# Early fusion on one core: rows sorted by expert, eight phases instead of one loop over pairs

### Which function is being tuned?

```python
h = concat([tok(x), txt], axis=1)                       # 64 x 165 x 256
h = h + latent_attention(layernorm(h), ...)             # q = x W_q; k, v rebuilt from 64 latents; decay; 16 heads of 16
h = h + ffn(layernorm(h), ...)
def ffn(src):
    xn = layer_norm(src, ln1_w, ln1_b)
    x = src + moa(xn)
    return x + moe_ffn(layer_norm(x, ln2_w, ln2_b))
def moa(x):
    gates = topk_gates(x @ gate_w, 2)                   # two of 8 are not zero
    q = (einsum('bsd,edh->bseh', x, q_w) + q_b) * 128 ** -0.5
    k, v = x @ k_w + k_b, x @ v_w + v_b                 # shared by the experts
    scores = einsum('bqeh,bkh->beqk', q, k) + relative_positions(q, rel_table)
    ctx = einsum('beqk,bkh->bqeh', softmax(scores), v)
    return einsum('bqeh,ehd,bqe->bqd', ctx, o_w, gates) + gates @ o_b
def moe_ffn(x):
    gates = topk_gates(x @ gate_w, 2)                   # two of 16 are not zero
    h = relu(einsum('bsd,edh->bseh', x, w1) + b1)
    return einsum('bseh,ehd,bse->bsd', h, w2, gates) + gates @ b2
```

### Which lines change?

The program is cut into eight phases with a barrier after each. (0) Patches and set-up. (1) Latent attention of all pairs, unrolled in Python without a hardware loop, with projections, output, norms, keys, values and gate logits as side jobs at fixed places between the heads; what later phases need goes to DRAM. (2) VectorE finds the two best of 8 experts for each of 10,560 rows and counts a place for each of the 21,120 (row, expert) choices, sorted by expert, each expert padded to whole tiles of 128; GpSimd scatters the rows to these places with 192 indirect transfers of 110 rows; 172 tiles then go through the query weights of their own expert. (3) The attention of two queries per row, pair by pair: six indirect gathers bring a pair's queries, six indirect scatters take its contexts back to the sorted places. (4) 172 tiles through the output weights. (5) 192 indirect gathers, combining by gate, norm, and logits of the feed-forward gates. (6) The same choosing and 192 scatters for 16 experts, then 180 tiles through both feed-forward weights. (7) 192 gathers and the sum.

```diff
-            def expert_up(m, e):
-
-                if e == 0:
-                    wait_all(pe, (fgT_ready, m * 2 + 2))
-                else:
-                    wait_all(pe, (relu_ready, m * EF + e))
-                for k in range(HALF):
-                    mm(HB[:, 0:PAIR], w1[:, e, k, :], x2T[:, k, :], start=k == 0, stop=k == 1)
-                if e:
-                    wait_all(pe, (gated_ready, m * EF + e))
-                mm(GB[:, 0:PAIR], pick[:, e, :], partsT[:, :], start=True, stop=True).then_inc(up_done, 1)
...
-            def expert_down(m, e):
-                if e == 0:
-                    into_tiles(True, False, lambda j: gatesT_f[:, j * TT:(j + 1) * TT], b2[:, :], True)
-                pe.wait_ge(gated_ready, at(pe, m * EF + e + 1))
-                into_tiles(False, e == EF - 1, lambda j: hg[:, e % 2, j * TT:(j + 1) * TT], w2[:, e, :], False).then_inc(down_done, 1)
-
...
-            with pe.Fori(0, pairs - 2) as n:
-                latent_attention(n + 1, n)
-                mixture_of_attention(n + 1, n, True)
-            latent_attention(pairs - 1, pairs - 2)
-            mixture_of_attention(pairs - 1, pairs - 2, False)
...
+def tiles_of(tokens, experts):
+    return (2 * tokens + experts * 127) // 128
...
+        def end_phase():
+
+            nc.clear_and_free_semaphores(list(held))
+            held.clear()
+            nc.all_engine_barrier()
...
+        SIDE_JOBS = {0: (("keys", -2, "a"), ("logits", -2, "v")), 1: (("values", -2, "v"),), 2: (("rest", -2, "v"),),
+                     3: (("xa0", 1, "a"),), 4: (("xa1", 1, "a"),), 5: (("q0", 1, "a"),), 6: (("div1", -1, "v"),),
+                     7: (("q1", 1, "a"),), 8: (("out01", -1, "v"),), 9: (("out2", -1, "v"),), 10: (("lat", 1, "a"),),
+                     11: (("k0", 1, "a"), ("k1", 1, "a")), 12: (("k2", 1, "a"), ("k3", 1, "a")),
+                     13: (("vmain", 1, "a"), ("vrem", 1, "v")), 14: (("div0", 0, "v"), ("x10", -1, "a")), 15: (("x11", -1, "a"),)}
+        job_no, job_turn, jobs_at = {}, {}, {}
...
+                    for n in range(-1, pairs + 2):
+                        for s in range(STEPS):
+                            u = n * STEPS + s
+                            if 0 <= u < UNITS:
+                                scores(u)
+                            if u >= 5 and u % 2 and (u - 5) // 2 < UNITS // 2:
+                                tran_rem((u - 5) // 2)
+                            if 0 <= u - 3 < UNITS:
+                                tran_main(u - 3)
+                            if u >= 8 and u % 4 == 0 and (u - 8) // 4 < UNITS // 4:
+                                group_values((u - 8) // 4)
+                            for what, k in jobs_at.get((n, s), ()):
...
+                link(nc.vector.tensor_reduce(best[k][:, :], value[:, :, :], AX.X, ALU.max))
...
+            nc.vector.tensor_tensor(as_rows(5), full(2), full(3), ALU.add).then_inc(sync["hot"], 1)
...
+                link(nc.vector.tensor_tensor_scan(many[0][:, c:d], w["ones"][0:TT, 0:d - c], banks_of[3 + i][0:TT, 0:d - c],
+                                                  0.0 if i == 0 else many[0][:, c - 1:c], ALU.mult, ALU.add))
...
+                nc.vector.tensor_copy(pos[k][:, :], two[3][:, :]).then_inc(sync["placed"], 1)
...
+        def count_rows(pe, E, hot, sync, banks_of):
+
+            cols = TILES * E
+            pe.wait_ge(sync["hot"], 1)
+            for i, c in enumerate(range(0, cols, 512)):
+                d = min(c + 512, cols)
+                nc.tensor.matmul(banks_of[i][0:TT, 0:d - c], below[:, :], hot[:, c:d], start=True, stop=True)
+                last = nc.tensor.matmul(banks_of[3 + i][0:TT, 0:d - c], ones[0:TT, 0:TT], hot[:, c:d], start=True, stop=True)
+            last.then_inc(sync["counted"], 1)
...
+                        for p in range(pairs):
+                            pool.wait_ge(xr_in[p % 4], 16 * (p // 4 + 1))
+                            for j in range(3):
+                                for k in range(2):
+                                    nc.gpsimd.indirect_dma_start(xs_dram[:, :], bass.IndirectOffsetOnAxis(ap=pos_a[k][:, 3 * p + j:3 * p + j + 1], axis=0),
+                                                                 xr[p % 4][:, j, :], None).then_inc(xr_out[p % 4], 16)
...
+                                pe.wait_ge(xt_in[i % 4], 16 * (i // 4 + 1))
+                                if i >= 2:
+                                    pe.wait_ge(x1t_act, i - 1)
+                                    pe.wait_ge(x1t_dve, i - 1)
+                                nc.tensor.transpose(banks[i % 2][:, 0:128], xt[i % 4][:, 0:128], ident[:])
+                                nc.tensor.transpose(banks[2 + i % 2][:, 0:128], xt[i % 4][:, 128:256], ident[:]).then_inc(xt_turned, 1)
+                            if i:
+                                k = i - 1
+                                e = pe.value_load(of_a[0:1, k:k + 1], min_val=0, max_val=EA - 1)
+                                pe.wait_ge(x1t_act, k + 1)
+                                pe.wait_ge(x1t_dve, k + 1)
+                                if k >= 2:
+                                    pe.wait_ge(q_taken, k - 1)
+                                for c in range(HALF):
+                                    mm(banks[4 + k % 2][:, 0:128], x1t[k % 2][:, c, :], qw[:, bass.ds(e, 1), c, :].rearrange("p a d -> p (a d)"), start=c == 0, stop=False)
+                                mm(banks[4 + k % 2][:, 0:128], ones[0:1, :], qbr[:, bass.ds(e * 128, 128)], start=False, stop=True).then_inc(q_done, 1)
+                end_phase()
...
+                Q_LAG, REL_LAG, SC_LAG, PT_LAG, PV_LAG, ROW_LAG = 0, 1, 3, 4, 5, 6
+                turns = range(pairs + ROW_LAG + 1)
+
+                def pair_at(it, lag):
+
+                    return [it - lag] if 0 <= it - lag < pairs else []
+
+                with nc.Block() as block:
...
+                            if p >= 3:
+                                pool.wait_ge(qt_done, 2 * (p - 3) + 2)
+                            for k in range(2):
+                                for j in range(3):
+                                    nc.gpsimd.indirect_dma_start(qg[p % 3][:, j, k, :], None, qs_dram[:, :],
+                                                                 bass.IndirectOffsetOnAxis(ap=pos_a[k][:, 3 * p + j:3 * p + j + 1], axis=0)).then_inc(qg_in[p % 3], 16)
+
+                        for p in range(min(2, pairs)):
+                            gather(p)
+                        for it in turns:
+                            for p in pair_at(it, -2):
+                                gather(p)
+                            for p in pair_at(it, ROW_LAG):
+                                pool.wait_ge(row_taken, 2 * p + 2)
+                                for k in range(2):
+                                    for j in range(3):
+                                        nc.gpsimd.indirect_dma_start(cs_rows, bass.IndirectOffsetOnAxis(ap=pos_a[k][:, 3 * p + j:3 * p + j + 1], axis=0),
+                                                                     cr[p % 2][:, j, k, :], None).then_inc(cr_out[p % 2], 16)
+                        for b in range(2):
...
+                            for p in pair_at(it, SC_LAG):
+                                for k in range(2):
+                                    U = 2 * p + k
+                                    dve.wait_ge(sc_done, U + 1)
+                                    dve.wait_ge(bias_in[U % 4], 64 * (U // 4 + 1))
+                                    if U >= 2:
+                                        dve.wait_ge(prob_ready, U - 1)
+                                    nc.vector.tensor_tensor(sc[U % 2][:], SB[U % 2][:, 0:3 * SEQ].rearrange("p (s k) -> p s k", s=3), bias[U % 4][:], ALU.add).then_inc(sc_taken, 1)
+                                    dve.wait_ge(sc_taken, U + 1)
+                                    nc.vector.tensor_reduce(nmax[U % 2][:], sc[U % 2][:], AX.X, ALU.max, negate=True).then_inc(max_ready, 1)
+                                for k in range(2):
+                                    U = 2 * p + k
+                                    dve.wait_ge(prob_ready, U + 1)
+                                    link(nc.vector.reciprocal(mrs[U % 2][:, :], msum[U % 2][:, :]))
+                                    linked()
+                                    whole = prob[p % 2][:, :, k * SEQ:(k + 1) * SEQ]
+                                    nc.vector.tensor_tensor(whole, whole, columns(mrs[U % 2][:, :], SEQ), ALU.mult).then_inc(prob_whole, 1)
+                            for p in pair_at(it, ROW_LAG):
...
+                                nc.tensor.transpose(banks[i % 2][:, 0:128], ci[i % 6][:, :], ident[:]).then_inc(ci_turned, 1)
+                            if i:
+                                k = i - 1
+                                e = pe.value_load(of_a[0:1, k:k + 1], min_val=0, max_val=EA - 1)
+                                pe.wait_ge(ct_ready, k + 1)
```

(244 more changed lines are left out.)

2511 lines of the change are left out of this document (1376 added, 1135 removed).

### What does the profiler show before the change?

The page is one execution under the profiler, slowest core; times in us unless marked ns, Lnnn a source line. Parts: engine busy times, 40 slices in busy tenths (PEclk is TensorE's granted clock), DMA queues, the critical chain, the costliest instruction groups (busy, mean ns, idle before and its releaser), DMA issues.

```text
span 6303.5 us, 94216 instructions
## 1 busy us (share of the span) xinstructions
PE 5934.6 (94%) x31517; PEld 4010.1 (64%) x31517; DVE 2574.7 (41%) x7419; ACT 2534.6 (40%) x7985; POOL 245.7 (4%) x498
## 2 busy tenths in 40 slices
PE   5799999999999999999999999999999999999998
PEld 3466666666666666666666666666666666666666
DVE  4344443344443444443344444344444344444343
ACT  2244333343444444443343344444343344343442
POOL 0000000000000000000000000000000000000000
PEclk9588888888989888898888998888898888898988
DMA  5011111011110011111011111011111011111001
GB/s 124 9 38 42 42 42 36 10 40 42 42 42 29 16 40 42 42 42 40 5 40 42 42 42 39 10 36 42 42 42 41 5 39 42 42 42 41 15 29 42
DMA packets 243431, 233.38 MB, mean 37 GB/s; under 512 B 28108, under 2 KB 240244, under 8 KB 242900
## 3 DMA queue, kind: packets, MB, share of 16 engines
q1 hardware_dynamic: 239812, 224.99, 11.6%
q10 hardware_dynamic: 3136, 1.84, 0.1%
HBM read 84.22 MB, written 142.54 MB: 36 GB/s over the span
## 4 chain that ended last, share of the span: by engine, by line
PE 74%; issue 13%; DMA 5%; DVE 5%; ACT 2%; POOL 1%; SPq 0%; ACTq 0%; POOLq 0%; DVEq 0%
PE bank L1217 14%; PE bank L1304 13%; PE bank L1286 6%; PE bank L1232 6%; DMA rel_span<-arena 5%; PE bank L1354 4%; PE bank L1393 4%; PE bank L1404 3%; PE bank L1447 3%; PE bank L1448 2%; PE bank L1177 2%; PE bank L1239 2%; PE bank L1189 1%; PE bank L1289 1%; PE bank L1255 1%
## 5 line engine op out<-in xcount | busy, mean ns | idle before, releaser
L640 ACT ACTIVATE arena<-arena,nmax 128x165 f32<-128x165 f32 x2304 | 970.5, 424 | 323.1 <-DVE nmax L927 304.8
L1217 PE MATMUL bank<-arena 16*128 16x165 f32 (+1 forms) x4096 | 936.3, 418 | 0.0
L1304 PE MATMUL bank<-w,arena 128*110 128x256 f32 x3072 | 828.0, 407 | 0.0
L648 ACT COPY arena<-bank 128x384 f32<-128x384 f32 x768 | 366.0, 477 | 1056.6 <-PE bank L1232 957.8
L1286 PE MATMUL bank<-arena,w 128*128 128x330 f32 x2048 | 765.7, 502 | 1.1 <-ACT arena L660 0.6
L1217 PEld LDWEIGHTS bank<-arena 16*128 16x128 f32 (+1 forms) x4096 | 491.2, 197 | 424.2 <-issue 411.8
L920 DVE TENSOR_TENSOR arena<-bank,decay 128x495 f32<-128x495 f32 x512 | 345.2, 674 | 990.8 <-PE bank L1217 990.8
L1232 PE MATMUL bank<-ident,arena 128*128 128x128 f32 x2304 | 491.2, 331 | 159.7 <-ACT arena L648 75.3
L1304 PEld LDWEIGHTS bank<-w,arena 128*110 128x110 f32 x3072 | 519.2, 183 | 182.2 <-issue 54.5
L935 DVE TENSOR_TENSOR arena<-bank,arena 128x330 f32<-128x330 f32 x512 | 256.4, 501 | 860.1 <-ACT arena L660 860.1
L927 DVE TENSOR_REDUCE nmax<-arena 128x3 f32<-128x495 f32 x768 | 513.9, 669 | 26.4
(11 more groups left out here) (161 smaller groups left out, 6921.1 us busy)
## 6 DMA issues: line engine op xcount, KB each, us to landing
rel_span<-arena SPq DMA_DIRECT2D x256, 493.5 KB, 6.3
arena<-rel_span SPq DMA_DIRECT2D x512, 82.5 KB
arena<-rel_span SPq DMA_DIRECT2D x512, 23.8 KB
out<-resid SPq DMA_DIRECT2D x32, 330.0 KB
arena<-in_x SPq DMA_DIRECT2D x12, 576.0 KB, 8.0
h_in<-in_txt SPq DMA_DIRECT2D x32, 110.0 KB
h_in<-in_txt SPq DMA_DIRECT2D x32, 73.0 KB
patch_tokens<-arena SPq DMA_DIRECT2D x4, 576.0 KB, 3.6
```

The source lines that it names most:

```text
L640: last = nc.scalar.activation(prob[:, parity, s, u % 2 * SEQ:(u % 2 + 1) * SEQ], sc[:, u % 2, s, :], ACT.Exp, bias=nmax[:, u % 2, s:s + 1] ...
L648: nc.scalar.copy(ptm[:, u % 4, :], PT[:, 0:WIDE]).then_inc(pt_taken, 1)
L1217: last = mm(S_BANKS[h % 2][row:row + rows, s * SEQ:(s + 1) * SEQ], qT[32 * j:32 * j + HD, g, col:col + rows], kT[32 * j:32 * j + HD, g, a ...
L1304: i = mm(ACC[j // 2][0:TT, (j % 2) * D:(j % 2 + 1) * D], lhs(j), rhs, start=seq_start and j != 1, stop=last_, skip_group_check=True)
```

### How fast was the old version?

| | |
|---|---|
| time, median of 3 | 6229.99 us (6217.96 to 6232.78) |
| span of the profiled execution (its page gives no other time of it) | 6303.5 us |
| busy: PE, PEld, DVE, ACT, POOL | 5934.6, 4010.1, 2574.7, 2534.6, 245.7 us |
| PE, feed-forward experts: L1286, L1304 on w, L1289 | 765.7, 828.0, 171.2 us |
| PE, attention experts: L1354, L1304 on ow, L1393, L1404, L1447, L1448 | 406.3, 370.1, 326.3, 300.9, 259.8, 256.4 us |
| PE, transposes of probabilities (a third of them for attention experts): L1232, L1239 | 491.2, 218.0 us |
| chain that ended last, by engine | PE 74%, issue 13%, DMA 5%, DVE 5% |
| patches and set-up, until TensorE's last matmul of set-up | 185 us |
| DMA | 233.38 MB, mean 37 GB/s |

### Did it help?

Change in run time: +3.3%.

The changed kernel takes 6442.61 us (median of 4, 6436.76 to 6444.59) against 6231.39 us (6217.96 to 6245.93) of the kernel before: a ratio of 1.033 (95% interval 1.030 to 1.037), so 3.3% slower. The forecast was 5,500 us.

What follows compares the result with a forecast made beforehand. TensorE was taken to set the pace before, with most of 3,900 us of dense expert work going; remaining and new phases, including 1,000 us of serial indirect transfers, summed to 5,525, forecast as 5,500 us, 8 in 10 between 5,000 and 6,200.

Steps and rivals of the forecast that it cites:

- set-up and latent attention: Patches and set-up 185 us as before; latent attention 63 us of matmuls, 69 with waits, per pair, 2,250 us.
- sorting and scattering for 8 experts: First of two VectorE sortings, 150 us for both, and a scatter of 192 indirect transfers, 250 us.
- 172 query tiles: Query tiles: about 1 us of TensorE, but a four-engine chain of 2 us each, 340 us.
- attention of the chosen experts: Chosen attention: 11 us of TensorE per pair, near 18 with its softmax chain, 660 us.
- 172 output tiles: Output tiles after the chosen attention: 300 us, given without a breakdown.
- gathering and combining: A gather of 192 indirect transfers, 250 us, and 50 more where VectorE's combining is longer.
- hidden tiles (180, 3 us) 550: Feed-forward hidden layer of the chosen experts: 180 tiles at 3 us each, 550 us.
- a granted clock of 0.84: TensorE in the kernel before: busy 181.7 us of a 189 us stretch, one pair of images, at this clock.
- The strongest way to end slower: Indirect transfers costing 2.5 us of GpSimd: 920 us more, chosen attention 30 us a pair, about 6,800 us; slower had 0.14.
- The 1.3 us each of the sum: Indirect transfers, 192 in each of two scatters and two gathers: 1.3 us each, four times 250 us, 1,000.
- The dense experts' work: Hidden layer, gate rows and attention experts: two of 16 and two of 8 computed, most of 3,900 us goes.

### Why was the forecast wrong?

The forecast said 5,500 us and the changed kernel took 6,443, slower than the 6,231 before. The terms of its sum against the phases of the changed kernel's trace:

| phase | forecast us | measured us |
|---|---|---|
| set-up and latent attention | 2,435 | 2,443 |
| sorting and scattering for 8 experts | 325 | 284 |
| 172 query tiles | 340 | 378 |
| attention of the chosen experts | 660 | 561 |
| 172 output tiles | 300 | 415 |
| gathering and combining | 300 | 309 |
| sorting and scattering for 16 experts | 325 | 315 |
| 180 hidden tiles | 550 | 1,465 |
| last gathers | 250 | 269 |
| barriers | 40 | inside the rows |
| sum | 5,525 | 6,439 |

The forecast's 150 us of sorting and 1,000 of indirect transfers are split evenly here over their phases, with 50 more on combining; 6,439 us is the span of the execution whose trace was read.

**The step that failed is one term: "hidden tiles (180, 3 us) 550".** The forecast put 3 us a tile without working it out: its sum has no wait for a tile's load, as if the loads were always ahead, and no lower clock. A tile took 8.1 us, and the phase 915 us more than forecast. The errors of all other terms, from 99 us too much to 115 too little, cancel to a microsecond, which is luck. Two causes, both shown by runs, made the hidden tiles slow.

**The main cause is the order of SyncE's queue in the hidden phase.** Its program loads tile i+3 and then waits for result i before it stores that and goes on to the next load. TensorE reaches result i only in its step that starts with tile i+3. Three tiles ahead minus a lag of three is nothing ahead: each load was issued only behind the store of a result, landed about 2.2 us later, and TensorE waited 529.5 us in the phase, 3.0 us a tile. With only the stores moved to GpSimd's idle queue the phase fell from 1,465 to 828 us and the kernel took 5,808.5 us, 0.927 (0.922 to 0.932) of the kernel before instead of 1.033 (1.030 to 1.037). That one edit turns the loss into a gain, and TensorE was then busy for 827 of the 828 us. The query tiles have the same queue program with a lag of one, and they had no such wait: TensorE was busy for 378 of 378 us.

**The second cause is TensorE's half clock in the tile phases.** The forecast named a granted clock of 0.84, from a stretch of the kernel before, and no other for the new phases. In the changed kernel the query, output and hidden tiles ran at 0.50, 1.2 GHz. Each tile adds its bias by a matmul of one row. With these done as 128 rows, almost all of them zero, the clock rose to 0.96 in the query and 0.99 in the output tiles, and that edit alone gave 5,965.0 us. With the bias matmuls left out and nothing in their place it rose to 0.88 and 0.95, so it was the one-row matmuls that held it down there, not a lack of work. In the hidden tiles the wait was by itself enough for a low clock: without bias matmuls, but with the queue as it was, they stayed at 0.50, and with 128 rows they took 1,290 us at 0.64. With the stores moved alone they took 828 us at 0.50. With both edits the kernel took 5,149.9 us beside 6,268.0 us before, the hidden tiles 2.6 us each at 0.99: the 3 us of the forecast are about what a tile costs when neither cause is there. The half clock is also why the output tiles were 115 us over: 2.4 us each, 1.2 us at the high clock.

**The fear was misplaced.** The strongest way to end slower was named as indirect transfers of 2.5 us each on GpSimd. The 1.3 us each of the sum, which no row of the kernel before gave and which was in that sense a guess, was right: the records of two neighbours in the first scatter of the changed kernel (start us, us) are 1.29 us apart, 0.99 us of work and 0.30 of issue.

```profile
2640.29 0.99 POOL L1161 DMA_INDIRECT sorted_rows<-xr,pos_a  x1 [0.30 <-issue]
2641.58 0.99 POOL L1161 DMA_INDIRECT sorted_rows<-xr,pos_a  x1 [0.30 <-issue]
```

**What held.** The dense experts' work went, 1,594 us of the hidden layer's two weights becoming 410 us even at half clock. The latent attention ended within 8 us of the forecast, but by two errors that cancel. The forecast had 63 us of matmuls and 6 of waits a pair (32 times 69 is 2,208 us; its sum took 2,250). Measured, TensorE was busy for 2,214 of the 2,245 us from 185 to 2,430, 69 us a pair: there was next to no wait, and the matmuls were dearer, at a mean clock of 0.78. The chosen attention was 99 us cheaper than thought.

So the expected gain was there, and was given back in a phase with little work: a chain of load, matmuls at half clock, copy and store, run through 180 times without overlap. The text of the changed kernel showed the wait before any run: the depth of the loads and the order of the queue stand in SyncE's program of that phase, the lag of the results in TensorE's.

### What carries over to other kernels?

Where one queue both loads inputs and stores results, subtract the pipeline's lag from the depth of the loads; what is left is the real prefetch, whatever the number of buffers, and at zero every step holds a whole transfer. Put the stores on another queue that is idle, as was done here; loading further ahead than the lag should do the same, but was not tried. When work is cut into small tiles, look at the granted clock of each new phase and at matmuls that fill few rows: here a duration from a dense phase could not be carried over before that, as the output tiles' 2.4 us instead of 1.2 show.

### What was not expected of the hardware?

TensorE recorded busy for 378 of 378 us and for 827 of 828 us stayed at a granted clock of 0.50 when part of its matmuls had one row. The one-row matmuls were 136 of the 378 us in the query tiles and 209 of the 415 us in the output tiles. The same matmuls with 128 rows ran at 0.96 and 0.99 there, and at 0.99 in the hidden tiles once these did not wait for loads. Without the one-row matmuls the clock was 0.88 in the query and 0.95 in the output tiles although TensorE was busy only 72 and 77% of the time. The Trainium skill, page "TensorE: Matmul & The Clock Gate", Part 1, says that "the default state is throttled, and activity releases the throttle". In the tile phases recorded busy time did not tell whether it is released: at full busy time it was not, and at 72% busy it mostly was.

The latent attention swung between both levels (1.44 and 2.50 us for the same eight instructions) with TensorE busy for 399 of 400 us; what makes it fall there was not tried and stays open.
